# Attention over packed scores: the lookahead of the job loop goes from two to three, and waits are repeated at every group

**Profile.** One profiled execution on the slowest core, in us unless ns is written; L12 is line 12 of the kernel. 1 busy time (PEld: TensorE's weight loads), 2 busy tenths in 40 slices (PEclk: granted clock), 3 DMA queues, 4 the chain that ended last, 5 costly groups with the idle time before them and its releaser, 6 DMA issues. The chain is left out here.

```text
span 5659.7 us, 48600 instructions; the slowest of 8 cores (5637.3 to 5659.7 us)
## 1 busy us (share of the span) xinstructions
PE 3330.2 (59%) x12354; PEld 1140.0 (20%) x12354; DVE 1950.4 (34%) x3170; ACT 1835.2 (32%) x2257; POOL 191.7 (3%) x182
## 2 busy tenths in 40 slices
PE   0455555565665654555656650112588788888887
PEld 0121111111001211111110010000244344344443
DVE  2334333333333333333333335798710101101101
ACT  0005454664762043636646750000011111111111
POOL 0000101000000001000000000000000000000000
PEclk9976656555556866565565555555589898898898
DMA  3210101000001111010010005422100000000000
GB/s 87 81 56 14 51 8 50 6 7 33 6 6 40 49 42 52 9 36 21 6 34 6 5 12 178 127 72 73 57 30 16 27 19 16 30 16 16 31 16 16
DMA packets 91368, 205.76 MB, mean 36 GB/s; under 512 B 16823, under 2 KB 17080, under 8 KB 91100
## 3 DMA queue, kind: packets, MB, share of 16 engines
q1 hardware_dynamic: 81820, 169.09, 10.1%
q0 software_dynamic: 9280, 33.56, 1.5%
HBM read 168.79 MB, written 33.82 MB: 36 GB/s over the span
## 5 line engine op out<-in xcount | busy, mean ns | idle before, releaser
L553 DVE TENSOR_TENSOR a_p<-a_ph 128x1024 bf16<-128x1024 bf16 x640 | 446.1, 697 | 1320.5 <-ACT a_ph L550 1233.6
L545 ACT ACTIVATE a_tE<-psA 128x1024 f32<-128x1024 f32 x640 | 656.0, 1025 | 528.0 <-PE psA L535 497.7
L975 PE MATMUL psA<-b_Wp,b_h 128*128 128x512 bf16 x2048 | 580.5, 410 | 297.8 <-DVE b_Wp L819 276.9
L550 ACT ACTIVATE a_ph<-a_tE 128x1024 bf16<-128x1024 f32 x640 | 676.7, 1057 | 61.6 <-DVE a_p L553 2.6
L581 PE MATMUL psO<-a_p,a_V 128*65 128x512 bf16 x640 | 331.7, 621 | 519.0 <-DVE a_p L553 310.6
L535 PE MATMUL psA<-a_Q,a_K 64*128 64x512 bf16 x1280 | 634.2, 596 | 2.2 <-DVE a_Q L475 2.2
L581 PE MATMUL psU<-a_p,a_V 128*65 128x512 bf16 x640 | 315.4, 593 | 512.9 <-DVE a_p L553 274.3
L947 ACT ACTIVATE b_h<-psO,g_bfccol 128x256 bf16<-128x256 f32 x256 | 121.9, 476 | 948.3 <-PE psO L939 946.9
L1003 DVE TENSOR_SCALAR b_u<-psU 16x256 bf16<-16x256 f32 x16 | 6.6, 412 | 1106.8 <-PE psU L983 1106.8
L931 PE MATMUL psO<-b_X1T,b_Wfc 128*128 128x256 bf16 x2048 | 305.6, 299 | 72.7 <-DVE b_Wfc L819 60.0
L404 PE MATMUL psA<-a_xT,a_wqkv 128*128 128x512 bf16 x512 | 126.3, 413 | 317.9 <-DVE a_xT L291 317.9
(11 more groups left out here) (97 smaller groups left out, 2952.5 us busy)
## 6 DMA issues: line engine op xcount, KB each, us to landing
g_wstg<-xT SPq DMA_DIRECT2D x128, 256.0 KB
a_xf<-x SPq DMA_DIRECT2D x32, 512.0 KB
g_bc<-recb SPq DMA_DIRECT2D x128, 128.0 KB
x1scr<-g_xo POOLq DMA_DIRECT2D x32, 512.0 KB, 4.4
b_ws<-wfcT SPq DMA_DIRECT2D x64, 256.0 KB
b_ws<-wpF SPq DMA_DIRECT2D x64, 256.0 KB
b_x1f<-x1scr SPq DMA_DIRECT2D x32, 512.0 KB
b_ws<-wfcT SPq DMA_DIRECT2D x32, 512.0 KB
```

The costliest lines, as they stand in the source:

```text
L545: ve = kb.op("scalar", lambda E, pp=pp: E.activation(a_tE[:, :], psA[:, pp * 1024:(pp + 1) * 1024], AF.Exp, scale=0.125), waits=[(sPE, sco ...
L550: vl = kb.op("scalar", lambda E: E.activation(a_ph[:, :], a_tE[:, :], AF.Ln, bias=1.0), waits=[(sDV, st.get("ph_sq", 0))], inc=sAC)
L553: vsq = kb.op("vector", lambda E, pp=pp: E.tensor_tensor(a_p2[:, pp * 1024:(pp + 1) * 1024], a_ph[:, :], a_ph[:, :], ALU.mult), waits=[(sA ...
L975: kb.op("tensor", lambda E, q=q, tc2=tc2, oh=oh, pp=pp, f=f: E.matmul(psA[:, q * 512:(q + 1) * 512], b_h[:, pp * 256 + tc2 * 128: pp * 256 ...
```

**Timings so far.**

| what | value |
| --- | --- |
| measured, median of 2 (range) | 5681.53 us (5665.23 to 5697.84) |
| profiled execution, its own time | 5661.21 us |
| profiled execution, span of the slowest core | 5659.7 us |
| PE busy | 3330.2 us (59%) |
| PEld busy | 1140.0 us (20%) |
| DVE busy | 1950.4 us (34%) |
| ACT busy | 1835.2 us (32%) |
| granted TensorE clock, mean of the span | 0.679 of full speed |

**Computes.**

```python
# x: 16 x 2048 x 1024, 16 heads of 64
scores = einsum('bhqd,bhkd->bhqk', q, k) * hs ** (-0.5)
p = softplus(scores)
p = p * p
p = p * causal
attn = p / (sum(p, axis=-1, keepdims=True) + 1e-09)
out = einsum('bhqk,bhkd->bhqd', attn, v)
x = layernorm(x + (out @ w_proj.T + b_proj))
# feed-forward, 1024 -> 4096 -> 1024, each linear W quantised plus a rank-16 pair A, B
h = gelu(qat_lora_linear(x, W_fc, b_fc, A_fc, B_fc))
x = layernorm(x + qat_lora_linear(h, W_proj, b_proj, A_proj, B_proj))
```

**Patch.** Four edits. The lookahead LA goes from 2 to 3, so that TensorE's order becomes the AV matmuls of job idx - 3, then the scores of job idx. As the AV matmuls of job idx - 2 then stand behind the scores of job idx in program order, the square's wait for them is looked up when the program is emitted. The halves of psA and of a_p2 stay two each. Waits that stood at the first group alone now stand at every group: of the query projection, the scores, the output projection and the fc matmuls.

```diff
@@ query projection, j == 0
-                            w = [(sDV, st["psA_free"][bank]),
+                            w = [(sDV, xtq_ready), (sDV, st["psA_free"][bank]),
                                  (sAC, st.get("exp_bank", [0, 0])[bank // 2])]
-                            if qf == 0:
-                                w.append((sDV, xtq_ready))
@@ job loop
-                    LA = 2
+                    LA = 3
@@ emit_scores_softplus
-                        w0 = [(sAC, st.get("exp_bank", [0, 0])[pp])]
-                        if idx < 2:
-                            w0 += [q_ready_t, (sDV, kv_ready)]
+                        w0 = [(sAC, st.get("exp_bank", [0, 0])[pp]),
+                              q_ready_t, (sDV, kv_ready)]
...
                             waits=[(sAC, vl),
-                                   (sPE, avpe_of[idx - 2] if idx >= 2 else 0)],
+                                   (sPE, (lambda i2=idx - 2, d=avpe_of:
+                                          d.get(i2, 0))
+                                    if idx >= 2 else 0)],
                             inc=sDV)
@@ output projection
-                            w = list(wfree)
-                            if tc == 0 and oh == 0:
-                                w.append((sDV, O_ready))
+                            w = [(sDV, O_ready)] + wfree
@@ emit_fc
-                        wfc = [(sAC, stB["psF_free"][pp])]
-                        if f == 0:
-                            wfc.append((sDV, u_ready))
-                        if f % CC == 0:
-                            wfc.append((sDV, qfc_gate[f // CC]))
+                        wfc = [(sAC, stB["psF_free"][pp]), (sDV, u_ready),
+                               (sDV, qfc_gate[f // CC])]
```

**Estimate beforehand.** The prediction took a ring through scores, Exp, Ln, square and AV matmuls to bound the job loop. About 280 us of ScalarE's wait for scores, less 80 us, gave about 200 us gain: 5470 us, range 5400 to 5575.

**Outcome.** Run time went down by 5.2%.

The changed kernel takes 5395.12 us (median of 11 runs, 5351.99 to 5538.59) against 5667.04 us (median of 10 runs). The ratio is 0.9482, with a 95% interval of 0.9441 to 0.9522: 5.2% faster, or about 294 us by the ratio. In a few executions the cores of one die run at a lower granted clock and take longer; the ratio leaves those out. The profiled execution took 5427.85 us, with a span of 5426.3 us on its slowest core.

What follows compares the result with a forecast made beforehand.

Steps and rivals of the forecast that it cites:

- a ring over two jobs: Job loop: scores wait for AV matmuls two jobs back; 2.89 us between AV pairs against ScalarE's 2.26 us from Exp to Exp.
- a sum of 200 us: Whole kernel: forecast gain of about 200 us, from about 280 us of ScalarE's wait for scores less 80 us.
- the wait for scores inside the stages, 280 us: ScalarE's 497.7 us wait for scores, without 215.3 us at the second sequence's start; about 280 us was to go.
- The deduction of 80 us: Taken off the gain for stage starts, query chunks before scores on TensorE, and squares held behind the DMA of L627.
- The query chunks: Chunks still standing before scores on TensorE, counted only as a loss, within the 80 us taken off.
- The check by the job: Job loop: 0.63 us over roughly 400 jobs not next to a head's end, 250 us before losses.
- The head's end: ScalarE's wait at each head's end, 311.7 us in all, stays because ScalarE still stands behind a square and L599.
- The repeated waits: TensorE's added waits are for values long reached and cost nothing; at 0.1 us each, 944 in feed-forward would cost 94 us.

**Why the prediction fell just short of the gain.**

**The direction and the mechanism were right.** The job loop was bound by a ring over two jobs: scores, Exp, Ln, square, AV matmuls, with the next scores behind them on TensorE, 5.40 us for two jobs, 2.70 us a job. With three jobs of lookahead ScalarE became the bound at 2.26 us, as was forecast. This is the main cause of the result. The kernel with the lookahead at three and no repeated waits takes 5364.95 us against 5685.96 us, a ratio of 0.9438 (0.9400 to 0.9476), and ScalarE's wait for scores inside the stages falls from about 280 us to 0.7 us. The masked multiplies confirm the ring: leaving them out is worth 112 us at lookahead two and 50 us at three.

**The size was off: a sum of 200 us (5470 us, so 211 us under the 5681.53 us then known) was forecast, 272 us measured by the medians, 294 us by the ratio.** The median, 5395 us, lies 5 us under the range's lower end of 5400 us. The sum took the wait for scores inside the stages, 280 us, as gain and 80 us off it. The 280 us held: on core 3 278 us went. Two steps behind it failed, and both made the forecast too small:

- The deduction of 80 us "for the stage starts, for the query chunks that still stand before scores on TensorE, and for squares held behind the DMA of L627" was too large. The wait for scores vanished inside the stages, stage starts and chunks included, so these cost nothing. The squares held back cost 37 us (the Ln's wait for the square, 2.0 to 39.4 us). Another 26 us, which the deduction didn't name, went for the most part to ScalarE's short pauses between instructions. That is 63 us in place of 80.
- The query chunks were counted with the wrong sign. ScalarE waited 152.3 us for chunks before, because it copies each finished chunk ahead of the job's Exp. This wait stood among the waits of the kernel before (154.0 us on core 5) and had no term in the sum. It fell to 56.4 us, 96 us of gain, the larger of the two errors. In lookahead two the copy came late: Ln ended at 645.04 us, and the copy of the chunk began 4.68 us later. At three the scores and the chunk finish while ScalarE still has a job in hand, and the copy follows without a wait. The kernel before, core 3, and then the kernel after, core 3:

```profile
643.98 1.06 ACT L550 ACTIVATE a_ph<-a_tE 128x1024 bf16<-128x1024 f32 x1
649.72 0.60 ACT L517 ACTIVATE a_Q<-psT 128x512 bf16<-128x512 f32 x1 [4.68 <-PE psT L509]
```

```profile
692.25 1.06 ACT L547 ACTIVATE a_ph<-a_tE 128x1024 bf16<-128x1024 f32 x1
693.40 0.60 ACT L515 ACTIVATE a_Q<-psT 128x512 bf16<-128x512 f32 x1
```

That such a wait is mostly time on the path was shown at lookahead two: with only the copy moved behind the job's Exp and Ln the kernel took 5594.69 us against 5689.03 us, ratio 0.9845 (0.9819 to 0.9870), 88 us less, for 102.5 us less of that wait.

In all, on core 3: 278 us of scores, 96 us of chunks and 8 us at heads' ends gained, 37 us of squares, 26 us of pauses and 26 us at the start of the second sequence lost, 293 us.

**The check by the job was right by luck.** The prediction took 2.89 us as the steady spacing of the AV matmuls, and 0.63 us over some 400 jobs gave it 250 us, near the 280 us of the waits. But 2.89 us is the longer half of an uneven pair, 2.51 and 2.89. At 2.70 us a job the same working gives 0.44 us and about 180 us. About 100 us of the 280 us stand before the first Exp of each head, which that working left out. The 280 us came from the row of waits and didn't depend on it.

**The head's end.** It was forecast that ScalarE's wait at each head's end stays, and it did, 311.7 to 302.4 us. That is also why the stages j = 0 gained nothing: with two jobs a head, the square, the masks and the sum's copy out of PSUM end each head's wait, at two and at three. ScalarE waited 54.8 us there in the first such stage before, and only 2.2 us for scores; with the lookahead alone it waited 54.0 us at the heads' ends.

**The repeated waits** were given no cost, and with them alone, at lookahead two, the kernel showed none: 5691.63 against 5685.96 us, 1.0015 (0.9990 to 1.0041). The edit repeats 2262 waits: 1248 at the scores, 944 at the fc matmuls, 56 at the output projection and 14 at the query projection. The changed kernel's trace has 50862 instructions against 48600, just these 2262 more, and all of them are semaphore instructions on TensorE. The Trainium skill, "Perfetto Trace Analysis", section "Identifying Dependency Chains", says that an instruction which waits on several engines may have semaphore instructions put ahead of it. The count in the trace agrees with that, and their time didn't show. Whether they hold back the changed kernel by the 0.4% that lies between its ratio (0.9482) and that of the lookahead alone (0.9438) stays open, since the two intervals overlap. In the attention part of core 3 the one long stretch that differs, the second sequence's K and V, also ran at a lower granted clock there (0.65 against 0.71).

The Trainium skill, "Perfetto Trace Analysis", section "Optimization Strategy", says that a gap which repeats on the engine that should be saturated can mean too few buffers for the next tile. Before the change ScalarE had such a gap before the Exp at about half of its 640 jobs (312 waits). Here it closed with the buffers left at two each; the order of work on TensorE was what made it.

**What to carry to other kernels.**

When the work that fills a buffer and the work that reads it stand in one engine's program order, write down the ring that passes through it, divide it by the lookahead, and compare it with the busiest engine's own time per job: here 5.40 us over two jobs, 2.70 us a job, against 2.26 us. Measure the ring over whole turns; one gap between neighbours read 2.51 us and the next 2.89 us. Here the gain was that difference plus every other wait of ScalarE that the same order caused. So sum all waits of the engine that becomes the bound, the small ones too, before taking anything off. In this kernel the lookahead to stop at was the first at which the ring's share was under the bound. With two halves of the intermediate buffer a_p2, a fourth job ahead put the release of a half behind other work on TensorE, and a head's last step behind a masked job on VectorE: the kernel took 5461.89 us against 5364.95 us at three, 98 us by the ratios of the 320 us that the third had brought.

**What the runs showed that I had not expected.**

- The lookahead at four is slower than at three by 1.8% (0.9611 against 0.9438), with no wait for scores inside the stages. The loss is at the heads' ends of the stages with two and four jobs a head, where the wait grew from 303.7 to 413.3 us over the span.
- In 300 us from within a stage j = 3 TensorE's granted clock stays at 0.50 of full speed, the 1.2 GHz level, although its busy time rises from 187 to 220 us. Stretches of core 3 (us, busy PE, PEld, DVE, ACT, POOL with counts, PEclk, DMA share, GB/s), before and then after:

```profile
3000.00:3300.00 300.00, 186.93 (x376) 29.50 (x374) 100.33 (x163) 212.08 (x213) 0.00 (x0) 0.50 0.02 6
```

```profile
2720.00:3020.00 300.00, 220.46 (x443) 34.83 (x442) 118.89 (x194) 246.56 (x249) 0.00 (x0) 0.50 0.02 6
```

ScalarE is busy 82% of the stretch after, and the 26.2 us at heads' ends are the largest wait left in it.
